# Sorting attention edges in two counting passes instead of three, in a four-layer graph kernel

### What does this kernel compute?

```python
x = x + L0_gnn(_layernorm(x), edge_index, ...)      # sum over edges, four dense layers
x = x + L0_ffn(_layernorm(x), ...)                  # 2 of 6 experts a node
x = x + L1_gnn(_layernorm(x), edge_weight, ...)     # weighted sum over edges
x = x + L1_ffn(_layernorm(x), ...)
x = x + L2_gnn(_layernorm(x), edge_index, ...)      # two sums over edges
x = x + L2_ffn(_layernorm(x), ..., L2_ffn_edge_index)
...
# L2_ffn: attention over the edges, grouped by their target
loops = jnp.arange(M)
src = jnp.concatenate([edge_index[0], loops])
dst = jnp.concatenate([edge_index[1], loops])
e = leaky_relu(a_src[src] + a_dst[dst])
e_max = segment_max(e, dst)
ee = jnp.exp(e - e_max[dst])
denom = segment_sum(ee, dst)
agg = segment_sum(h[src] * (ee / denom[dst])[:, :, None], dst)
```

### What does the change do?

The digits are 64 and 50, so there are two passes and 562 sends. The first pass is no longer numbered in the first sum and sent between windows of `chain_w`; it is counted in the stage that sends rows to the first experts, placed there and during the first experts, and sent from the weighted sum on. The second pass is numbered in the first sum of the third layer. The one-hot rows of a digit are built again when it is placed, in groups of 22 or 16 digits, each group with its own reduction. In a combining norm TensorE multiplies a quad right behind its turn. Some semaphores become global.

```diff
-DIGIT = 16
-DIGITS = (DIGIT, DIGIT, (EGP - E_GAT) // DIGIT ** 2 + 1)
+DIGITS = (64, 50)
...
         for b in range(DIGITS[k]):
-            last = dve.tensor_scalar(self.hot[:, b, :], digit, self.c["lane"][:, b:b + 1], None, ALU.is_equal, ALU.add,
-                                     accum_out=self.total[:, b:b + 1])
-            st.done(last)
-            if b % 6 == 5:
+            if b >= 3:
+                dve.wait_ge(st.sem, st.turn + st.n - 2)
+            st.done(dve.tensor_scalar(self.ring[:, b % 3, :], digit, self.c["lane"][:, b:b + 1], None, ALU.is_equal,
+                                      ALU.add, accum_out=self.total[:, b:b + 1]))
+            if b % 7 == 6:
                 yield
...
+    def place(self, st, k, each):
+
+        n, g = DIGITS[k], self.group
+        ones = self.c["ones"][:, 0:1].to_broadcast([LANES, TG])
+        for at in range(0, n, g):
+            m = min(g, n - at)
+            found, counted = {}, {}
+            for i in range(m + 2):
+                dve = st.eng
+                if i < m:
+                    st.done(dve.tensor_scalar(self.hot[:, i, :], self.digit, self.c["lane"][:, at + i:at + i + 1], None,
+                                              ALU.is_equal))
+                    found[i] = st.n
+                if 1 <= i <= m:
+                    dve.wait_ge(st.sem, found[i - 1])
+                    st.done(dve.tensor_tensor_scan(self.ring[:, i % 3, :], ones, self.hot[:, i - 1, :],
+                                                   self.first[:, at + i - 1:at + i], ALU.mult, ALU.add))
+                    counted[i - 1] = st.n
+                if i >= 2:
+                    dve.wait_ge(st.sem, counted[i - 2])
+                    st.done(dve.tensor_tensor(self.hot[:, i - 2, :], self.hot[:, i - 2, :], self.ring[:, (i - 1) % 3, :],
+                                              ALU.mult))
+                if i % each == each - 1:
+                    yield
+            st.all()
+            to = self.part if at else self.key
+            for half in (slice(0, TG // 2), slice(TG // 2, TG)):
                 yield
+                st.done(st.eng.tensor_reduce(to[:, half], self.hot[:, 0:m, half].rearrange("p b i -> p i b"), AX.X, ALU.add))
+            st.all()
+            if at:
+                st.then(st.eng.tensor_tensor(self.key, self.key, self.part, ALU.add))
+        st.then(st.eng.tensor_copy(self.slot[k], self.key))
+        st.eng.sem_inc(self.numbered[k], 1)
...
+class NumberingInExperts:
...
+    def count(self, dve):
+
+        self.st = Steps(dve, self.order.step[self.k])
+        for _ in self.order.totals(dve, self.st, self.k):
+            pass
+        self.order.starts(dve, self.st, self.k, self.ps)
+        self.places = self.order.place(self.st, self.k, self.each)
+        for _ in range(self.pieces):
+            next(self.places, None)
...
             for q, (t, n) in enumerate(quads()):
                 turn(q, t, n)
-                if product is not None and q:
+                if product is not None and combine is not None:
+                    multiply(q, t, n)
+                elif product is not None and q:
                     multiply(q - 1, *quads()[q - 1])
-            if product is not None:
+            if product is not None and combine is None:
                 multiply(q, t, n)
...
+            if numbering is not None:
+                for t in range(tiles):
+                    finish(t, t // 2, t % 2)
+                    numbering.on_vector(dve, t == tiles - 3)
+                return
...
-        dense_sum(nc, "L0g_sum", c, tmp(), adjacent, y, features=yt, own=eps1, beside=(chain_w, 26, (order, 0, 2, 15)),
-                  aside=Numbering(order, 0, 2, 6))
+        dense_sum(nc, "L0g_sum", c, tmp(), adjacent, y, features=yt, own=eps1, beside=(chain_w, 26))
...
-        turns = {1: 5, 2: 19, 3: 19}
+        turns = {1: 5, 2: 20, 3: 21}
...
-            (w["L0_ffn_expert_w3"], w["L0_ffn_expert_b3"]), ACT.Relu, (chain_w, None, (order, 0, 2, 0)))
+            (w["L0_ffn_expert_w3"], w["L0_ffn_expert_b3"]), ACT.Relu, (chain_w, None),
+            NumberingInExperts(order, 0, 10, 3))
...
-                  beside=(order, 0, TG, 16), aside=Numbering(order, 1, 20, 25), stats=row_stats)
+                  beside=(order, 0, 212), stats=row_stats)
...
-                   ACT.Gelu_apprx_tanh, beside=(order, 1, 145), stats=row_stats)
+                   ACT.Gelu_apprx_tanh, beside=(order, 0, TG), stats=row_stats)
...
-                  beside=(order, 1, TG, 24), aside=Numbering(order, 2, 15, 19))
+                  beside=(order, 1, 24), aside=NumberingInSum(order, 1, 0, 7, 3))
...
-              (small[:, 0:4], w["L2_gnn_b1"]), ht, ACT.Relu, beside=(order, 2, 72))
+              (small[:, 0:4], w["L2_gnn_b1"]), ht, ACT.Relu, beside=(order, 1, 72))
```

More of the change, by code:

```diff
@@ L32 @@
 LOOPS_IN = E_GAT - LOOPS_AT * TG
-DIGIT = 16
-DIGITS = (DIGIT, DIGIT, (EGP - E_GAT) // DIGIT ** 2 + 1)
+DIGITS = (64, 50)
 SOURCES = 4096
-assert EGP - E_GAT <= DIGIT ** 2 * DIGITS[2] and (EGP - E_GAT) * SOURCES < 2 ** 24
+assert EGP - E_GAT <= DIGITS[0] * DIGITS[1] and (EGP - E_GAT) * SOURCES < 2 ** 24
 CHUNK = 4 * P
@@ L264, in __init__ @@
         self.c, self.tables, self.given = c, tables, (targets, sources)
-        homes = [(a.take(TG), a.take(TG, dtype=I32)) for a in homes]
-        homes.insert(0, homes[0])
-        self.rec, self.slot = zip(*homes)
+        self.rec, self.slot = zip(*((a.take(TG), a.take(TG, dtype=I32)) for a in homes))
         sems = lambda name: [ctx.enter_context(nc.semaphore(f"attention_edges_{name}{k}")) for k in range(len(DIGITS))]
@@ L270, in __init__ @@
         self.loaded, self.numbered, self.sent = sems("loaded"), sems("numbered"), sems("sent")
+        self.step, self.totalled, self.summed = sems("step"), sems("totalled"), sems("summed")
         self.at = [0] * len(DIGITS)
@@ L275, in rows, with work @@
         return self.tables[k].rearrange("(p t) o -> p (t o)", p=LANES)
-    def work(self, a, b):
-        self.hot = a.take(DIGIT, TG)
+    def work(self, a, b, group):
+        self.group = group
+        self.hot = a.take(group, TG)
         self.ring = b.take(3, TG)
[L280 to L285, removed]
+        self.key, self.high, self.digit, self.part = b.take(TG), b.take(TG), b.take(TG), b.take(TG)
+        self.total, self.count, self.upto, self.first = (b.take(max(DIGITS)) for _ in range(4))
     def load(self, eng, k):
@@ L306, in totals @@
             st.then(dve.scalar_tensor_tensor(self.rec[0], key, float(SOURCES), high, ALU.mult, ALU.add))
[L307 to L313, removed]
-        else:
-            rounded(dve, st, digit, self.rec[2], float(SOURCES * DIGIT ** 2 // 2 - 1), SOURCES * DIGIT ** 2)
+            rounded(dve, st, high, key, (DIGITS[0] - 1) / 2, DIGITS[0])
@@ L316, in totals @@
+            st.then(dve.scalar_tensor_tensor(digit, high, -float(DIGITS[0]), key, ALU.mult, ALU.add))
+        else:
+            size = SOURCES * DIGITS[0]
+            rounded(dve, st, digit, self.rec[1], float(size // 2 - 1), size)
         yield
         for b in range(DIGITS[k]):
-            last = dve.tensor_scalar(self.hot[:, b, :], digit, self.c["lane"][:, b:b + 1], None, ALU.is_equal, ALU.add,
-                                     accum_out=self.total[:, b:b + 1])
-            st.done(last)
@@ L321, in totals @@
-            if b % 6 == 5:
+            if b >= 3:
[3 more added lines that the diff above has]
+            if b % 7 == 6:
                 yield
         st.all()
-        dve.sem_inc(self.totalled, 1)
-        yield
+        dve.sem_inc(self.totalled[k], 1)
     def prefix(self, pe, k, ps):
-        n = DIGITS[k]
@@ L329, in prefix @@
-        pe.wait_ge(self.totalled, 1)
+        n, of = DIGITS[k], max(DIGITS)
+        pe.wait_ge(self.totalled[k], 1)
         pe.matmul(ps[:, 0:n], self.c["ones"], self.total[:, 0:n], start=True, stop=True)
-        pe.matmul(ps[:, DIGIT:DIGIT + n], self.c["before"], self.total[:, 0:n], start=True, stop=True)\
-            .then_inc(self.summed, 1)
+        pe.matmul(ps[:, of:of + n], self.c["before"], self.total[:, 0:n], start=True, stop=True)\
+            .then_inc(self.summed[k], 1)
     def starts(self, dve, st, k, ps):
-        n = DIGITS[k]
+        n, of = DIGITS[k], max(DIGITS)
@@ L336, in starts @@
         count, upto, first = (v[:, 0:n] for v in (self.count, self.upto, self.first))
-        dve.wait_ge(self.summed, 1)
+        dve.wait_ge(self.summed[k], 1)
         st.then(dve.tensor_copy(count, ps[:, 0:n]))
@@ new lines, in starts @@
+        st.then(dve.tensor_tensor(first, first, ps[:, of:of + n], ALU.add))
+    def place(self, st, k, each):
[24 more added lines that the diff above has]
+            for half in (slice(0, TG // 2), slice(TG // 2, TG)):
+                yield
+                st.done(st.eng.tensor_reduce(to[:, half], self.hot[:, 0:m, half].rearrange("p b i -> p i b"), AX.X, ALU.add))
[4 more added lines that the diff above has]
```

(137 more changed lines are left out.)

3 lines of the change are left out of this document (removed).

### What does the profiler show before the change?

One profiled execution on the slowest core, in us unless ns is written; L12 is line 12 of the kernel. 1 busy time (PEld: TensorE's weight loads), 2 busy tenths in 40 slices (PEclk: granted clock), 3 DMA queues, 4 the chain that ended last, 5 costly groups with the idle time before them and its releaser, 6 DMA issues. The chain is left out here.

```text
span 5337.4 us, 42594 instructions
## 1 busy us (share of the span) xinstructions
PE 3248.3 (61%) x14656; PEld 2350.1 (44%) x14656; DVE 1768.5 (33%) x3178; ACT 614.7 (12%) x1131; POOL 2972.0 (56%) x2311
## 2 busy tenths in 40 slices
PE   4523003978796194797977989860000966982990
PEld 3413001443345183685643457750000855872880
DVE  8965001523345012214933313431111024330005
ACT  0000000004354041001210000000000320000230
POOL 2878886678787676543775467637765021004005
PEclk9999999989998597898988999985555988986995
DMA  7224554532212295341033203421112653413773
GB/s 305 1 25 105 135 119 105 150 77 16 16 1 31 49 241 122 130 147 57 1 106 117 88 10 136 138 62 19 17 20 70 214 156 117 145 60 114 217 214 90
DMA packets 480225, 525.94 MB, mean 99 GB/s; under 512 B 262953, under 2 KB 404531, under 8 KB 469190
## 3 DMA queue, kind: packets, MB, share of 16 engines
q1 hardware_dynamic: 246374, 370.36, 21.4%
q0 software_dynamic: 192160, 47.04, 10.0%
q10 hardware_dynamic: 41536, 106.52, 5.2%
HBM read 379.58 MB, written 143.71 MB: 98 GB/s over the span
## 5 line engine op out<-in xcount | busy, mean ns | idle before, releaser
L378 POOL DMA_INDIRECT attention_edges_by_digit<-arena x843 | 927.7, 1100 | 561.1 <-issue 321.6
L709 POOL DMA_INDIRECT edge_weights<-arena x392 | 661.5, 1688 | 224.2 <-issue 149.1
L709 POOL DMA_INDIRECT edge_counts<-arena x392 | 629.6, 1606 | 225.3 <-issue 135.7
L1803 POOL DMA_INDIRECT arena<-results_by_expert,arena x150 | 194.1, 1294 | 652.8 <-issue 387.2
L1030 DVE TENSOR_TENSOR arena<-arena 128x2500 f32<-128x2500 uint16 (+2 forms) x128 | 346.0, 2703 | 592.8 <-PE L3g_sum_sum L968 164.1
L964 PE MATMUL L0g_sum_sum<-arena 125*128 125x500 f32 (+1 forms) x700 | 266.3, 541 | 418.7 <-DVE arena L1030 418.7
L1386 PE MATMUL L0g_mlp_out<-arena 128*128 128x500 f32 (+1 forms) x1008 | 385.5, 545 | 85.4 <-DVE arena L1340 55.6
L964 PEld LDWEIGHTS L0g_sum_sum<-arena 125*128 125x128 f32 x700 | 125.3, 191 | 555.3 <-DVE arena L1030 419.0
L2172 POOL DMA_INDIRECT arena<-gat_src_rows,arena x282 | 271.2, 962 | 154.8 <-issue 154.8
L1386 PEld LDWEIGHTS L0g_mlp_out<-arena 128*128 128x128 f32 x1008 | 182.5, 192 | 288.4 <-issue 258.4
L968 PE MATMUL L2g_sum_sum<-arena 125*125 125x256 f32 x1250 | 274.2, 383 | 30.8 <-DVE arena L1030 30.8
(11 more groups left out here) (442 smaller groups left out, 4877.6 us busy)
## 6 DMA issues: line engine op xcount, KB each, us to landing
arena<-edge_counts SPq DMA_DIRECT2D x240, 625.0 KB, 5.0
arena<-in_L_ffn_w SPq DMA_DIRECT2D x84, 512.0 KB, 3.9
edge_weights<-arena ACTq DMA_DIRECT2D x25, 1562.5 KB, 5.5
edge_counts<-arena ACTq DMA_DIRECT2D x24, 1562.5 KB, 34.5
arena<-edge_weights SPq DMA_DIRECT2D x30, 1250.0 KB, 5.5
arena<-in_L_ffn_W SPq DMA_DIRECT2D x56, 512.0 KB, 4.3
arena<-rows_by_expert SPq DMA_DIRECT2D x98, 256.0 KB, 3.6
results_by_expert<-arena ACTq DMA_DIRECT2D x98, 256.0 KB, 4.2
```

The source lines that it names most:

```text
L378: pool.indirect_dma_start(table, bass.IndirectOffsetOnAxis(ap=self.slot[k][:, t:t + 1].bitcast(U32), axis=0), self.rec[k][:, t:t + 1], Non ...
L709: pool.indirect_dma_start(self.tables[k], bass.IndirectOffsetOnAxis(ap=self.idx[:, t:t + 1].bitcast(U32), axis=0), self.val[:, t:t + 1], N ...
L1803: pool.indirect_dma_start(self.rows[:, t % RING, i, :], None, self.table, bass.IndirectOffsetOnAxis(ap=self.slots[:, i, t:t + 1].bitcast(U ...
```

### How long did it take before?

| what | value |
|---|---|
| median of 3 runs | 5346.82 us (5343.18 to 5350.81) |
| profiled execution, its own time | 5339.24 us |
| its span | 5337.4 us |
| mean granted TensorE clock | 0.865 |
| TensorE (matmul) busy | 3248.3 us, 61% |
| GpSimd busy | 2972.0 us, 56% |
| VectorE busy | 1768.5 us, 33% |
| sorting sends, all passes | 843, 927.7 us busy |

### Did it help?

Run time went down by 1.7%.

The changed kernel took 5256.13 us (median of 4 runs, 5242.72 to 5263.19) against 5348.57 us of the kernel before beside it: a ratio of 0.9831, 95% interval [0.9814, 0.9848].

The account below looks back on a forecast made before the run. Stages run one after another between barriers, each ending with its last engine, so only waits showing a late engine give time back. Terms -48 -18 -7 -5 -27 +38 +8 -5 sum to -64: 5283 us, between 5240 and 5322.

Parts of the forecast that it names:

- the first layer: Elsewhere in the first layer, apart from its separately priced stages: removed sends mostly filled waits for landing, so only -5 us.
- The first experts: In the first experts' stage: GpSimd's shorter list gives perhaps -5 us.
- The combining norms: Two combining norms: multiplying each quad at once removes VectorE's 31.0 us wait until GpSimd's gathers bind; 24 us each, -48.
- The weighted sum: End of the first-layer weighted sum: VectorE is done 21.43 us early while GpSimd sends; new sends need no numbering there, -18 us.
- the norms with the gated half: Beside the gated half: fewer sends by GpSimd, about -7 us.
- The third layer's first sum: Early loading of pass two's records removes TensorE's 26.90 us stall, -27; numbering reaches the last step with 24 sends behind, +38.
- The rows' send stage: First experts' send stage: 64 totals and 22 placed digits need about 80 us of VectorE beside 74 us of GpSimd, +8.
- The way to slower: Numbering delays TensorE in the experts and the sum at full cost, about 90 us more, 5370 us; chance of slower 0.08.

### Why was the prediction right, and which term was wrong?

The forecast was 5283 us, 64 us less, and the kernel took 5256.13 us, 92 us less. The main cause of the measured outcome: GpSimd was the last engine at many of the barriers, and the shorter sort took its sends from there, while TensorE's new order in the two combining norms (a quad is multiplied right behind its turn) freed VectorE and then GpSimd. In the traces the stretch from the first sum to the rows' send stage gave 41.0 us, the weighted sum 21.2 us and the two combining norms 40.3 us. Measured apart, the new order in the kernel before gave a ratio of 0.9930, and the two-pass sort without it 0.9894; both together gave 0.9831.

The time lay inside the forecast's range, 5240 to 5322 us, with some luck: the first layer alone gave 36 us more than forecast, and the range held it because the two combining norms (8 us) and the first experts (10 us) fell short.

- **The term that failed** was the first layer: "Elsewhere in the first layer the removed sends mostly filled waits for landing: -5". The trace has -41.0 us from the first sum to the rows' send stage, and with GpSimd's old list alone put back there, 154 sends with it, the kernel took 5287.73 us, 31.6 us more than the changed one, with that stretch at 887.9 us against 888.3 before. The mechanism named was real: 130 sends had cost GpSimd 177.6 us in that stretch, and without them its adds of edge weights waited 110.5 us longer for a landing, about 60% of it. What failed was the step from "mostly" to almost nothing: what was left lay on GpSimd's tail at the barriers. In the first sum, which the forecast did not price by itself, GpSimd's last send came 21.5 us behind TensorE's last matmul; after the change 2.4 us. Behind the three dense layers VectorE had waited 4.4, 8.0 and 5.3 us at the barrier, and after the change 0.3 us each time. Together these four tails shrank by some 36 us. VectorE's first rows behind the dense layers, before and after:

```profile
1247.68 0.95 DVE L1300 BATCH_NORM_AGGREGATE arena<-batch_stats 128x2 f32<-128x42 f32 x4 [4.35 <-PEq L142]
1445.24 1.77 DVE L1300 BATCH_NORM_AGGREGATE arena<-batch_stats 128x2 f32<-128x42 f32 x8 [7.96 <-PEq L142]
1645.23 0.95 DVE L1300 BATCH_NORM_AGGREGATE arena<-batch_stats 128x2 f32<-128x42 f32 x4 [5.34 <-PEq L142]
```

```profile
1230.05 0.95 DVE L1326 BATCH_NORM_AGGREGATE arena<-batch_stats 128x2 f32<-128x42 f32 x4 [0.30 <-PEq L141]
1418.82 1.77 DVE L1326 BATCH_NORM_AGGREGATE arena<-batch_stats 128x2 f32<-128x42 f32 x8 [0.30 <-PEq L141]
1613.37 0.95 DVE L1326 BATCH_NORM_AGGREGATE arena<-batch_stats 128x2 f32<-128x42 f32 x4 [0.30 <-PEq L141]
```

- **The first experts** were to give 5 us by GpSimd's shorter list, and took 5.0 us more (201.7 to 206.6 us up to the next stage; 202.1 us with the two-pass sort alone, so that the size of this loss is not clear of the spread). GpSimd's list there did end earlier: before, its last send ended at 2060.1 us, behind TensorE's end at 2050; after, its last add ended at 1990.7 us, TensorE at 2040. The stage's tail behind TensorE fell from 21.3 to 3.4 us. But TensorE's own stretch grew from 180.4 to 203.2 us, with VectorE's busy time in it up from 20.1 to 106.1 us by the numbering placed there. TensorE stood 15 us more in it and was busy 8 us longer with the same 840 products, at a granted clock of 0.95 against 0.98. SyncE waits for VectorE's results before it loads the next weights, and that wait grew; the chain from there to TensorE was read from the traces and not tried by a run of its own. With the first layer's sends put back the stretch was 201.5 us, so GpSimd's list is not its cause.

The windows of TensorE's experts in the kernels before and after (stretch, its us, then busy us and instructions of PE, PEld, DVE, ACT and POOL, granted clock, DMA share, GB/s), each with SyncE's row from the waits of a slightly wider stretch (us in total, times, longest):

```profile
1869.60:2050.00 180.40, 175.59 (x840) 147.96 (x840) 20.10 (x30) 73.49 (x150) 138.36 (x102) 0.98 0.95 238
```

```profile
SPq L1652 <- DVE arena L1782: 31.4, 28, 2.2
```

```profile
1837.00:2040.20 203.20, 183.39 (x840) 152.38 (x840) 106.07 (x163) 73.18 (x150) 95.39 (x59) 0.95 0.85 211
```

```profile
SPq L1688 <- DVE arena L1817: 46.8, 24, 5.3
```

- **The combining norms**, forecast at 24 us each because VectorE stood 31.0 us waiting for products, gave 20.6 and 19.7 us in the traces; 5.0 us of that wait were left. GpSimd's gathers bound them afterwards, as named: GpSimd's own wait for VectorE fell from 12.8 to 0.6 us.
- **The weighted sum** (forecast -18) gave 21.2 us and the norms with the gated half (forecast -7) gave 9.5 us: the barrier's wait of an early VectorE was the right row to read.
- **The third layer's first sum** was the delicate term: 27 us of TensorE's stall gone, 38 us of late sends come, +11 in all. It measured +8.9 us. The numbering's 50 digits did run into the last step, and the 24 sends behind it ended 36.6 us after TensorE's last matmul. The reading of the stall was right: before the change VectorE, which makes TensorE's operands there, stood 36.97 us for the load of the second pass's records.

```profile
2897.21 0.31 DVE L434 TENSOR_SCALAR arena<-arena 128x281 f32<-128x281 f32 x1 [36.97 <-DMA arena<-attention_edges_by_digit]
```

- **The rows' send stage** was priced at +8 and measured +5.8 us (89.8 to 95.6 us).
- **The way to slower** named ahead, in which numbering delays TensorE in the experts and in the sum by its full time (about 90 us), did not come in the sum: TensorE's idle time behind VectorE's conversions there was 10.5 us after, against 36.0 us before. In the experts TensorE's stretch did grow, by 22.8 us beside 86 us more of VectorE.

The Trainium skill's page "Perfetto Trace Analysis", section "DMA Instruction — SWDGE (GPSIMD)", says that the time shown for a DMA that GpSimd issues ends when its descriptors are made, not when the data has moved. The trace agrees: an add's row ends after some 1.55 us, and the next window's first add still stands 1.71 us for a landing.

### What carries over to other kernels?

A barrier's price is read from both sides: an engine that waits there and the last instruction of the engine that comes late; go through all stages for such tails, the ones that seem bound by TensorE too. When work is taken from an engine that also waits for landings, part of it comes back as that wait: here 60%, and the rest still paid. Multiply a tile as soon as it is turned where the engine that takes the products also prepares the next tile.

### What did the runs show that was not expected?

**The granted clock can differ for identical work.** In the norm ahead of the attention, whose instructions the change leaves alone, TensorE ran at a mean granted clock of 0.80 in the kernel before and 0.57 in the profiled run of after. Windows of that norm, in the kernel before and in the kernel after:

```profile
3539.00:3565.00 26.00, 18.68 (x151) 18.34 (x151) 14.36 (x59) 7.52 (x16) 0.00 (x0) 0.80 0.10 13
```

```profile
3472.00:3506.50 34.50, 27.94 (x151) 27.83 (x151) 14.27 (x58) 7.65 (x16) 0.00 (x0) 0.57 0.07 10
```

The stage took 25.1 and 34.3 us; it took 24.8 us in the kernel before with the norms' new order, and 24.9 and 25.1 us in two further kernels with the two-pass sort (one without the new order, one with the first layer's sends put back). Eight turns took 1.05 us up to 3482 us in the kernel after and 1.91 us from 3484 us on, near the ratio of the two levels, 2.4 and 1.2 GHz; ahead of it TensorE had done the second sum and the same first turns in every run. The change is in two of the kernels that took some 25 us, so 9 us of the profiled execution of after look like a matter of the run; each kernel was profiled once, and what made the clock fall earlier in this one stays open. The Trainium skill's page "TensorE: Matmul & The Clock Gate", Part 1, says that the count of matmuls at the lower clock at a kernel's start varies from run to run of one kernel; the difference here stands in the middle of a kernel, and no run here repeats one kernel's profile.

**GpSimd's sends were slower beside one kind of VectorE's work than beside another.** In the rows' send stage of the kernel after, GpSimd's groups while VectorE counts totals (1747 to 1781 us) and while it places digits (1781 to 1810 us):

```profile
L1620 POOL DMA_INDIRECT rows_by_expert<-arena x23 | 27.3, 1186 | 12.6 <-issue 6.7 <-DVEq L1591 5.9
...
L1620 POOL DMA_INDIRECT rows_by_expert<-arena x17 | 25.4, 1496 | 5.2 <-issue 5.2
```

A send took 1186 ns beside the totals, which read one tensor, and 1496 ns beside scans and products, which read two; in the kernel before, with no numbering in this stage, the same sends took 1180 ns. The Trainium skill's page "SBUF — State Buffer", section "SBUF: two separate sides", says that VectorE and GpSimd share a pair of ports, which one instruction holds for its whole length when VectorE reads two tensors from SBUF and GpSimd reads it too; the trace agrees in direction, and no run here took it apart.
